# Choices of two against exp(0), the last result's tokens in a bank of their own, and two weighings of the last half by POOL

### What does this kernel compute?

```python
# per pixel x (32 channels), after its norm:
logits = x @ router_w + router_b          # 8 experts
p = softmax(logits)
top, idx = top_k(p, 2)                    # ties: the lower index
gate = top / sum(top)                     # 0 for the six others
out = sum_e gate_e * (x @ expert_w[e] + expert_b[e])
y = tokens_before + out
```

### What was edited?

The largest probability is found without a reduction: ScalarE computes exp(0) once (`top_value`), since the shifted largest logit is zero, and VectorE compares with it and multiplies by the tie ranks in one instruction. The tokens of the last result are put into bank 6 ahead of the result before it (`base`). In the last half experts 1 and 5 are evacuated by ScalarE and weighed by POOL, and each expert product waits for its own weighing. For the last two halves the last norm's scaling is in two parts with a wait each, and a small Exp follows the evacuation of the normed pixels.

```diff
--- before.py
+++ after.py
@@ -304,6 +304,8 @@
             t += apart * E1 + 1
 
             late = r == HB * (BLK - 1) - 1
+            if r == HB * BLK - 2:
+                at.append((LAST + 5 if late else t, "base", r + 1))
             at += [(LAST + 5 if late else t, "result", r), (LAST + 10 if late else t, "store", r)]
     at += [(beside(BEAT * BLK + 28), "last_in", 0), (DEFORM + 2 * HALF + 8, "biases", 0)]
     slots = [[] for _ in range(max(s for s, _, _ in at) + 1)]
@@ -314,6 +316,10 @@
 
 SLOTS = timetable()
 FILLS = 5
+SUMS = 6
+BY_POOL = (1, 5)
+SPLIT_FROM = HB * BLK - 2
+POOL_FROM = HB * BLK - 1
 SUMS_IN = {"even": 5, "odd": 6, "both": 7}
 
 
@@ -332,6 +338,8 @@
         for name, i in stages:
             if name in filling:
                 at = len(plan) % FILLS if slot < DEFORM else (2, 3, 7)[len(plan) % 3] if slot < LAST else (0, 1, 2, 3, 4, 5, 7)[len(plan) % 7]
+                if (name, i) == ("result", HB * BLK - 1):
+                    at = SUMS
                 plan.append(((name, i), at))
     return plan, front
 
@@ -352,6 +360,17 @@
 def by_act(v):
 
     return v >= XH * YB and v % 3 == 1
+
+
+def weighed(i):
+
+    q, e = divmod(i, E1)
+    late = max(0, q - POOL_FROM)
+    if q < POOL_FROM:
+        return False, i + 1
+    if e in BY_POOL:
+        return True, len(BY_POOL) * late + sum(k <= e for k in BY_POOL)
+    return False, E1 * POOL_FROM + (E1 - len(BY_POOL)) * late + sum(k not in BY_POOL for k in range(e + 1))
 
 
 def step_place(v):
@@ -385,6 +404,8 @@
         small = sb(ctx, "small", [P, SMALL_N])
         vec = sb(ctx, "vec", [P, 13])
         tok = sb(ctx, "tok", [TP, TOKS, C])
+        warm = sb(ctx, "warm", [TP, 2])
+        top_value = sb(ctx, "top_value", [TP, 1])
         lsum, lvar = (sb(ctx, n, [TP, TOKS]) for n in ("lsum", "lvar"))
         zb = sb(ctx, "zb", [TP, 32, C])
         halves16 = zb[:].rearrange("p s c -> p (s c)").bitcast(F16).rearrange("p (s i c) -> p s i c", s=32, i=2)
@@ -530,6 +551,8 @@
         mc3_ready, logit_ready, shifted_ready, rexp_ready, g16_ready, top_ready, g1t_ready = (
             sem(n) for n in ("mc3_ready", "logit_ready", "shifted_ready", "rexp_ready", "g16_ready", "top_ready", "g1t_ready"))
         bias_ready, gx_ready, y_ready = (sem(n) for n in ("bias_ready", "gx_ready", "y_ready"))
+        top_value_ready = sem("top_value_ready")
+        pool_gx_ready, front_normed, spread_out = sem("pool_gx_ready"), sem("front_normed"), sem("spread_out")
         xc_in = [sem(f"xc_in{i}") for i in range(2)]
 
         def fill_of(name, i):
@@ -662,6 +685,11 @@
                         hs = slice(h * SH3, (h + 1) * SH3)
                         ins = nc.gpsimd.tensor_tensor(q[:, hs].rearrange("p (m n) c -> p n m c", m=M4), z[:, hs].rearrange("p (n m) c -> p n m c", m=M4),
                                                       rec[:, hs, None].broadcast_to([TP, SH3, C]).rearrange("p (n m) c -> p n m c", m=M4), ALU.mult)
+                elif i == 3 and b >= SPLIT_FROM:
+                    front = M4 * M4 // 2
+                    nc.gpsimd.tensor_tensor(z[:, 0:front], z[:, 0:front], rec[:, 0:front, None].broadcast_to([TP, front, C]),
+                                            ALU.mult).then_inc(front_normed, 1)
+                    ins = nc.gpsimd.tensor_tensor(z[:, front:], z[:, front:], rec[:, front:, None].broadcast_to([TP, front, C]), ALU.mult)
                 else:
                     ins = nc.gpsimd.tensor_tensor(z, z, rec[:, :, None].broadcast_to(list(z.shape)), ALU.mult)
                 ins.then_inc(normed[i], 1)
@@ -730,7 +758,16 @@
             for q in range(2):
                 split_sums(q)
             products(2)
-            share = {"strips": strips, "split": rests, "whole": whole_rests, "clear": clear, "xsplit": lambda q: split_sums(q) if q >= 2 else None}
+            def weigh(i):
+
+                if not weighed(i)[0]:
+                    return
+                q, e = divmod(i, E1)
+                pool.wait_ge(spread_out, weighed(i)[1])
+                pool.wait_ge(xc_in[q % 2], 16 * M4 * (q // 2 + 1))
+                nc.gpsimd.tensor_tensor(gx[:, e], gx[:, e], xc[:, q % 2, e % M4], ALU.mult).then_inc(pool_gx_ready, 1)
+
+            share = {"spread": weigh, "strips": strips, "split": rests, "whole": whole_rests, "clear": clear, "xsplit": lambda q: split_sums(q) if q >= 2 else None}
             share |= {f"scale{i}": lambda b, i=i: ln_scale(i, b) for i in range(4)}
             for stages in SLOTS:
                 for name, i in stages:
@@ -1055,9 +1092,12 @@
 
                 g = b % 2
                 if i == 0:
+                    dve.wait_ge(top_value_ready, 1)
                     dve.wait_ge(rexp_ready, b + 1)
-                    largest(rl, g)
-                if i in (1, 4):
+                    step(nc.vector.scalar_tensor_tensor(rw[:, g], rl[:, g], top_value[:, 0:1], tie, ALU.is_ge, ALU.mult))
+                if i == 1:
+                    step(nc.vector.tensor_reduce(rmax2[:, g], rw[:, g], AX, ALU.max))
+                if i == 4:
                     rank(g)
                 if i == 2:
                     first(r1, g)
@@ -1083,6 +1123,8 @@
 
             def weigh(i):
 
+                if weighed(i)[0]:
+                    return
                 q, e = divmod(i, E1)
                 fl, n = fill_of("spread", i)
                 dve.wait_ge(filled, n)
@@ -1350,8 +1392,20 @@
                     act.wait_ge(filled, NUMBER["router", r - 2] + 1)
                     act.wait_ge(xc_in[r % 2], 16 * M4 * (r // 2))
                 evacuate("norm3", r, mc3[:, r % 2].rearrange("p n q -> p (n q)"), lambda fl: fl[:, 0:4 * TP], mc3_ready)
+                if r >= SPLIT_FROM:
+                    nc.scalar.activation(warm[:, r % 2:r % 2 + 1], const("eps5", TP), ACT.Exp)
+
+            def spread(i):
+
+                if not weighed(i)[0]:
+                    return
+                q, e = divmod(i, E1)
+                act.wait_ge(filled, NUMBER["result", q - 1] + 1)
+                evacuate("spread", i, gx[:, e], lambda fl: fl[:, 0:M4 * TP], spread_out)
 
             def router_exp(b):
+                if b == 0:
+                    nc.scalar.activation(top_value[:], const("eps5", TP), ACT.Exp, scale=0.0).then_inc(top_value_ready, 1)
                 act.wait_ge(shifted_ready, b + 1)
                 nc.scalar.activation(rl[:, b % 2], rl[:, b % 2], ACT.Exp).then_inc(rexp_ready, 1)
 
@@ -1365,7 +1419,8 @@
 
             share = {"norm0": images, "xsplit": high_sums, "kernel": high_kernel, "pairsum": high_pairs, "weights": split_weights, "even": even_sums, "norm1": pixels, "logits": logits, "exp": numerators, "gates_t": gates_by_token,
                      "pooled": pool_tokens, "hidden": hidden, "hidden_t": hidden_units, "high2": high_tokens, "norm2": last_norm_pixels, "affine": angles, "sine": sines, "places": hats,
-                     "split": highs, "whole": whole_highs, "norm3": last_pixels, "rexp": router_exp, "top_t": gates_by_channel, "store": result}
+                     "split": highs, "whole": whole_highs, "norm3": last_pixels, "rexp": router_exp, "top_t": gates_by_channel,
+                     "spread": spread, "store": result}
             share |= {f"square{i}": lambda b, i=i: ln_square(i, b) for i in range(4)}
             share |= {f"root{i}": lambda b, i=i: ln_root(i, b) for i in range(4)}
             for slot, stages in enumerate(SLOTS):
@@ -1395,6 +1450,9 @@
         def _(pe):
             def read_by(name, i):
 
+                if name == "spread":
+                    own, n = weighed(i)
+                    return spread_out if own else gx_ready, n
                 return {"norm0": xsum_ready, "kernel": wklo_ready, "pairsum": pairlo_ready, "conv_t": tok_conv, "norm1": mc2_ready,
                         "logits": lg_ready, "gates_t": gt_ready, "pooled": pooled_ready, "hidden": hidg_ready, "hidden_t": hid_ready,
                         "experts": eo_ready, "expert_t": bd_ready, "mix": tok_moe, "norm2": cg_ready, "affine": tanh_ready,
@@ -1689,8 +1747,11 @@
             def last_pixels(r):
 
                 to = fill("norm3", r)
-                pe.wait_ge(normed[3], r + 1)
                 for n in range(M4):
+                    if n == 0 and r >= SPLIT_FROM:
+                        pe.wait_ge(front_normed, r - SPLIT_FROM + 1)
+                    if n == (M4 // 2 if r >= SPLIT_FROM else 0):
+                        pe.wait_ge(normed[3], r + 1)
                     ins = nc.tensor.transpose(to[:, n * TP:(n + 1) * TP], z3[:, r % 2, n * M4:(n + 1) * M4].rearrange("p s c -> p (s c)"),
                                               ident[0:TP, 0:TP])
                 ins.then_inc(filled, 1)
@@ -1723,21 +1784,36 @@
                     half = slice(j * K3, (j + 1) * K3)
                     mm(to[j][:, 0:M4 * TP], spread[half, e + j], g1t[half, q % 2].rearrange("p n q -> p (n q)"), start=True, stop=True).then_inc(filled, 1)
 
-            def result(q):
```

(22 more changed lines are left out.)

### Where does the old version spend its time?

The page is one execution under the profiler, slowest core; times in us unless marked ns, Lnnn a source line. Parts: engine busy times, 40 slices in busy tenths (PEclk is TensorE's granted clock), DMA queues, the critical chain, the costliest instruction groups (busy, mean ns, idle before and its releaser), DMA issues.

```text
span 502.6 us, 17838 instructions
## 1 busy us (share of the span) xinstructions
PE 426.0 (85%) x7808; PEld 322.8 (64%) x7808; DVE 347.4 (69%) x645; ACT 252.2 (50%) x460; POOL 123.3 (25%) x119
## 2 busy tenths in 40 slices
PE   0367997999999759998999786999978999889566
PEld 0346764775766448876778675877866787667332
DVE  5987793727536536487539888847799586986883
ACT  6222344235585417866776576346743446444521
POOL 1281246011505400137105523004423021000100
PEclk9997998999999869998999899899988999999956
DMA  8300001000002500214102444001471001400320
GB/s 205 98 0 1 2 14 44 1 1 1 1 21 60 131 16 3 58 30 119 36 21 67 103 94 108 4 20 31 117 186 46 19 4 39 112 5 19 81 65 33
DMA packets 15223, 25.33 MB, mean 50 GB/s; under 512 B 2894, under 2 KB 12258, under 8 KB 15114
## 3 DMA queue, kind: packets, MB, share of 16 engines
q1 hardware_dynamic: 15146, 24.20, 19.4%
HBM read 4.92 MB, written 1.61 MB: 13 GB/s over the span
## 4 chain that ended last, share of the span: by engine, by line
PE 61%; DVE 23%; issue 6%; DMA 3%; ACT 3%; POOL 2%; SPq 1%; POOLq 0%; DVEq 0%; ACTq 0%
PE bank L1474 11%; PE bank L1628 8%; PE bank L1674 7%; PE bank L1649 7%; DVE sw L994 4%; PE bank L1596 3%; PE bank L1563 2%; PE bank L1741 2%; PE bank L1587 2%; DVE lsum L752 2%; DMA colhat<-angle 2%; PE bank L1724 2%; PE bank L1520 2%; DVE gx L1092 1%; DVE xn L756 1%
## 5 line engine op out<-in xcount | busy, mean ns | idle before, releaser
L994 DVE TENSOR_TENSOR sw<-bank,small 119x448 f32<-119x448 f32 x112 | 69.1, 618 | 37.2 <-PE bank L1628 36.1
L1649 PE MATMUL bank<-dconv_hi,cur 128*128 128x64 f16 (+1 forms) x784 | 70.3, 201 | 0.0
L1649 PE MATMUL bank<-dconv_lo,cur 128*128 128x64 f16 (+1 forms) x784 | 68.2, 201 | 0.0
L1628 PE MATMUL bank<-rows_dve,factor 128*128 128x112 f16 x448 | 43.7, 222 | 22.5 <-DVE sw L994 18.6
L1674 PE MATMUL bank<-sw,zw 119*32 119x56 f32 x3136 | 61.6, 220 | 0.0
L1329 ACT ACTIVATE zw<-bank 119x512 f32<-119x512 f32 x56 | 33.3, 594 | 56.2 <-PE bank L1649 56.0
L1649 PEld LDWEIGHTS bank<-dconv_hi,cur 128*128 128x128 f16 x784 | 60.1, 101 | 0.3 <-issue 0.2
L1322 ACT ACTIVATE sw<-bank 119x448 f32<-119x448 f32 x84 | 45.2, 538 | 26.6 <-PE bank L1628 26.6
L1649 PEld LDWEIGHTS bank<-dconv_lo,cur 128*128 128x128 f16 x784 | 57.6, 101 | 0.0
L1674 PEld LDWEIGHTS bank<-sw,zw 119*32 119x32 f32 x3136 | 46.2, 112 | 8.5 <-issue 3.6
L692 POOL COPY cur<-cg 128x578 f16<-128x578 f16 x48 | 30.4, 683 | 83.5 <-PE bank L1674 76.1
(11 more groups left out here) (193 smaller groups left out, 949.5 us busy)
## 6 DMA issues: line engine op xcount, KB each, us to landing
xc<-mc SPq DMA_DIRECT2D x32, 196.0 KB, 3.8
colhat<-angle SPq DMA_DIRECT2D x16, 343.0 KB
tok<-in_x SPq DMA_DIRECT2D x4, 392.0 KB
rows_dve<-whole_hi SPq DMA_DIRECT2D x16, 98.0 KB, 2.4
rows_dve<-whole_lo SPq DMA_DIRECT2D x16, 98.0 KB, 2.3
out<-yout SPq DMA_DIRECT2D x8, 196.0 KB, 1.9
rows_act<-whole_hi SPq DMA_DIRECT2D x16, 73.5 KB, 3.0
rows_act<-whole_lo SPq DMA_DIRECT2D x16, 73.5 KB, 2.4
```

What stands on the lines that cost most here:

```text
L994: nc.vector.tensor_tensor(sw[st % 2][:, u].rearrange("p t n a x -> p (t n a) x"), bank[n % 2][0:WIN, 0:size].rearrange("p (k x) -> p k x", ...
L1628: ins = mm(bank[n % 2][:, t * width:(t + 1) * width].rearrange("p (n a x) -> p n a x", n=M4, x=BW), factor[0:parts, u, t], src, start=True ...
L1649: ins = mm(to[:, :, pair * 2 * C:(pair + 1) * 2 * C], src, w[:, k:k + n], start=kk % ZSPLIT == 0 and pair == 0 and w is dconv_hi, stop=kk ...
```

### How fast was the old version?

| what | value |
| --- | --- |
| time, median of 3 (lowest to highest) | 507.64 us (507.05 to 508.57) |
| time of the profiled execution / its span | 504.42 us / 502.6 us |
| TensorE busy | 426.0 us, 85% |
| VectorE busy | 347.4 us, 69% |
| ScalarE busy | 252.2 us, 50% |
| POOL busy | 123.3 us, 25% |
| chain that ended last, by engine | PE 61%, DVE 23%, issue 6%, DMA 3%, ACT 3%, POOL 2% |
| granted TensorE clock, mean | 0.935 |

### Did it help?

The edit saved 1.2% of the run time.

| | before | changed |
| --- | --- | --- |
| median, beside each other the first time | 507.35 us (506.26 to 508.57, 4 runs) | 500.31 us (498.53 to 503.74, 4 runs) |
| ratio, 95% interval | | 0.988 (0.983 to 0.993) |
| profiled execution / its span | 504.42 / 502.6 us | 503.74 / 501.9 us |
| TensorE / VectorE / ScalarE / POOL busy | 426.0 / 347.4 / 252.2 / 123.3 us | 433.2 / 342.2 / 254.5 / 125.7 us |
| granted clock, mean | 0.935 | 0.927 |

The change is faster by 7.0 us by the medians. The two profiled executions differ by only 0.7 us, so they have to be read by stretches. TensorE sums the deformable part in bank 6, and ScalarE copies it out twelve times; these copies are marks that every profile has.

A forecast was written before the change was run, and what follows sets the result against it. The prediction had the change act on VectorE's eight choices and on the tail's chain across the engines. Its terms, 2.0 + 0.6 + 0.7 + 0.7 = 4.0 us, took 507.6 to 503.6; it predicted 503.7 us, range 501.6 to 506.0.

The forecast's parts named there:

- The last result's tokens ahead and two weighings off VectorE: Tail, last result: transposes go ahead into bank 6, two of eight weighings to ScalarE and POOL; products start 2.0 us sooner.
- both sides, TensorE's and VectorE's, must shrink for a gain: Tail, last result: TensorE's transposes (1.96 us) and VectorE's eight weighings (3.87 us) must both shrink before the expert products start sooner.
- The choice on the tail's chain: Tail: four steps from the first maximum to the second rank become two, at 0.32 us each; 0.6 us less.
- the reciprocal behind the previous choice: Tail, last norm: its reciprocal stands on VectorE behind the previous half's choice and comes some 0.4 us sooner.
- the scaling in two parts: Tail, last norm: half of POOL's 1.05 us scaling can overlap the transposes, about 0.3 us.
- The table load ahead gains nothing: Tail: the ScalarE table load moved ahead gains nothing, as VectorE is at the previous half's weighings by then.
- The transposes ahead could hold the products of the result before: Tail, rival: 2.0 us of transposes hold earlier products and gates; with POOL's slow weighing, 509.0 us; chance of slower 0.03.
- Six choices before the tail: Before the tail: VectorE gets back 3.8 us; TensorE waits 17.8 us for it there, so only 0.7 us comes through.

### Why the prediction had the direction and the tail right and the size too small

The kernel became 7.0 us faster by the medians, 507.35 to 500.31 us; the forecast was 4.0 us, 503.7 us (its own sum gives 503.6), with 501.6 as its lower end. TensorE sums the windows of the deformable part in bank 6 and ScalarE copies that bank out twelve times; the first and the last of these copies cut every profile into an opening, a middle of eleven stretches and a last stretch, the tail. The main cause, as forecast, is the tail: it took 36.0 and 35.4 us in two profiles of the kernel before and 32.5 and 31.7 us in two of the changed one, 3.6 us less on the means. What was missed lies in the middle, where the shorter choice of two (two steps fewer on VectorE, through the comparison with exp(0)) gave about 2 us and the forecast had 0.7. It is called the new choice here, the one before it the old.

- *The last result's tokens ahead and two weighings off VectorE: 2.0 us.* Right in size. From the first weighing of the last half to the end it was 9.8 and 9.7 us in the two profiles before and is 7.5 and 7.2 us. With the tokens put back late it was 9.4 us, some 2.0 us more than the mean of the changed kernel; with all eight weighings on VectorE it was 7.8 us, some 0.4 us more. The prediction also held that both sides, TensorE's and VectorE's, must shrink for a gain. That did not come out: with all eight weighings on VectorE, 3.88 us against 3.87 before, the products still started 1.73 us after the first weighing, as in the changed kernel, because each waits only for its own weighing. So the transposes are nearly all of this term and POOL's part is small; the single waits were not taken out by themselves. A weighing takes POOL 1.0 us and VectorE 0.48.
- *The choice on the tail's chain, 0.6 us, the reciprocal behind the previous choice, 0.4 us, and the scaling in two parts, 0.3 us.* Right as a sum, 1.3 us: from the last copy to the last half's first weighing it was 26.3 and 25.8 us and is 24.9 and 24.5 us. With the new choice alone in the kernel before, the last stretch was 34.6 us, 1.1 us less than the mean of 35.7. The scaling in two parts was not run by itself.
- *The table load ahead gains nothing.* The trace agrees: the exponential of the last half now begins 0.04 us after VectorE's shift has ended instead of 1.2 us, and VectorE is at the previous half's weighings until 485.4 us all the same.
- *The transposes ahead could hold the products of the result before.* They did not, by a margin of 0.33 us.
- *Six choices before the tail: TensorE waits 17.8 us for VectorE there, so only a part of the 3.8 us comes through, 0.7 us.* This step failed: the term was too small, it measured about 2.0 us, and it had no part for TensorE's clock. The middle took 237.9, 240.4 and 239.2 us in three profiles with the old choice (mean 239.2) and 236.0 to 238.3 us in five with the new one (mean 237.2). These ranges overlap; that the gain is real rests on the timed executions as well: with the new choice alone the kernel was 0.4 to 1.1% faster, 2 to 6 us, and only 1.1 us of that is in the tail, which leaves 1 to 5 us. The total of the waits was no measure of it: they are 18.1 us in the changed kernel's two profiles. On the means TensorE did the middle's instructions in 2.8 us less busy time (216.9 to 214.1 us), which is its rate, and was idle 0.8 us more (22.3 to 23.1).

The gain sits in three of the eleven stretches: the fourth, 18.1 to 16.9 us on the means, the ninth, 31.6 to 31.2, and the tenth, 16.4 to 15.3. The seventh went the other way, 16.4 to 16.9 us on the means and 17.8 and 17.9 us in two profiles; single other stretches moved either way, by up to 1.7 us against the old choice's mean. In the tenth most of the gain comes through TensorE's clock. With the old choice the granted clock fell to half rate there in two of three profiles, at 1.3 us each time; with the new one it stayed at full rate in all five; these are few profiles. The ninth ran at full rate in all eight profiles, so its 0.4 us is waiting alone. In the fourth, half rate was there in all three profiles with the old choice and in two of five with the new one, but most of that stretch's gain is not the clock. The first profile of the kernel before and the first of the changed one, whole stretch (busy times by engine, then granted clock, DMA share and GB/s), and behind them TensorE's first wait for VectorE in each, from the timeline:

```profile
309.58:327.43 17.85, 14.57 (x419) 12.28 (x420) 15.20 (x35) 6.99 (x15) 3.84 (x6) 0.90 0.01 3
312.44:329.21 16.77, 14.65 (x419) 12.18 (x420) 14.57 (x33) 6.99 (x15) 3.96 (x6) 0.90 0.01 3
```

```profile
310.75 0.38 PE L1628 MATMUL bank<-rows_dve,factor 128*128 128x112 f16 x4 [1.24 <-DVE sw L994]
312.93 0.38 PE L1686 MATMUL bank<-rows_dve,factor 128*128 128x112 f16 x4 [0.55 <-DVE sw L1031]
```

The granted clock and TensorE's busy time are the same, and the stretch is 1.1 us shorter, all of it in TensorE's idle time (3.28 to 2.12 us). The first wait, behind the choice's first steps on VectorE, is 0.8 to 1.2 us in the three profiles with the old choice and 0.4 to 0.7 us in the five with the new. Half rate cost the new choice there at most 0.5 us: 16.8 and 17.2 us with it, 16.7 to 16.9 without.

How the clock goes in the fourth stretch, in the first profile of the kernel before:

```profile
309.58:313.58 4.00, 1.52 (x36) 1.40 (x36) 3.83 (x9) 2.01 (x5) 3.84 (x6) 1.00 0.00 0
313.58:315.58 2.00, 1.21 (x42) 0.93 (x42) 1.83 (x7) 0.00 (x0) 0.00 (x0) 0.92 0.00 0
315.58:319.58 4.00, 4.00 (x86) 3.39 (x88) 3.51 (x9) 1.03 (x2) 0.00 (x0) 0.61 0.02 4
```

and in the second profile of the changed kernel:

```profile
309.35:313.35 4.00, 1.52 (x36) 1.40 (x36) 3.86 (x8) 2.00 (x5) 3.90 (x6) 1.00 0.02 4
313.35:315.35 2.00, 1.82 (x68) 1.36 (x69) 1.86 (x7) 0.00 (x0) 0.00 (x0) 1.00 0.00 0
315.35:319.35 4.00, 3.30 (x102) 2.69 (x105) 3.83 (x11) 1.19 (x3) 0.00 (x0) 1.00 0.02 4
```

After 4 us in which TensorE is mostly idle in both, it gets 1.82 instead of 1.21 us of work into the next 2 us. The clock then stays up, and it does 102 matmuls in 4 us, idle 0.7 us of them, where before it did 86 without a pause. The Trainium skill, in "TensorE: Matmul & The Clock Gate", Part 1, says that "the default state is throttled, and activity releases the throttle"; these rows agree so far as the clock of the kernel before fell, to 0.61, behind 4 us in which TensorE was busy for 1.52 us. But the changed kernel's second profile has the same 1.52 us and kept the full rate. Nor is it the 1.82 us behind them that decides: with all eight weighings on VectorE the same two windows held 1.52 and 1.81 us, and the clock fell to 0.50 in the next 2 us. What decides it in this stretch stays open.

The parts add up to the measured time within its interval. Timed alone, the new choice gave a ratio of 0.992 (0.989 to 0.996), about 4 us, and the rest of the change with the old choice 0.994 (0.990 to 0.998), about 3 us; the whole gave 0.988 and 0.986 in two comparisons. By stretches it is 3.6 us in the tail and 2.0 us in the middle, 5.6 us; the 1 to 2 us that are left to the 7.0 are within the interval of the ratio (0.983 to 0.993, 3.6 to 8.6 us) and have no stretch of their own. Of the 3.0 us by which the forecast fell short, the middle is thus 1.3 us, the tail 0.3 us (3.6 instead of 3.3), and the rest is not placed. Part of that rest is the median: over 23 executions of the kernel before and 6 of the changed one, timed together, the means are 507.0 and 500.6 us, 6.4 us apart. That the idle pieces of the old choice are what lowers the clock in the tenth stretch, and do not only go along with it, was not shown: no kernel was run that idles TensorE there by itself, and one profile with the same idle time kept the full rate.

### What carries over to other kernels?

Price a shorter chain on a feeding engine not only by the waits it shortens: the total of TensorE's waits for VectorE stayed at 18 us here while the middle became 2 us shorter. Look at the single stretches, each at its granted clock: in one the gain between two profiles was in the waits alone (1.1 us at an equal clock), in another mostly in the rate, where half rate cost 1.3 us in two of three profiles with the longer chain and in none of five with the shorter. Compare two versions by stretches between marks that both have, in more than one profile of each, because the opening, in which nothing was changed, moved by up to 4.5 us between profiles. Work that needs nothing from the last stage, such as the accumulation of tokens, can be put ahead into a bank of its own while the engine waits; what it must fit into is that wait (here with 0.33 us to spare). And where each product waits for its own operand, the operands need not all be ready sooner.

### What did the runs show of the hardware that was not expected?

The 3.3 us by which the changed kernel's first profile is longer in the opening begin among the matmuls from 25 us on. Those of 312 columns and the transposes beside them, in that profile:

```profile
26.40 0.51 PE L1532 MATMUL bank<-mc_hi,wk_hi 128*128 128x312 f16 x1
26.70 0.51 PE L1532 MATMUL bank<-mc_lo,wk_hi 128*128 128x312 f16 x1
27.00 0.52 PE L1532 MATMUL bank<-mc_hi,wk_lo 128*128 128x312 f16 x1
27.31 1.81 PE L1505 MATMUL bank<-ident,kpad 128*128 128x64 f32 x8
```

and in the second profile of the kernel before:

```profile
25.83 0.32 PE L1474 MATMUL bank<-mc_hi,wk_hi 128*128 128x312 f16 x1 [0.40 <-DVE mc_lo L771]
25.99 0.33 PE L1474 MATMUL bank<-mc_lo,wk_hi 128*128 128x312 f16 x1
26.15 0.33 PE L1474 MATMUL bank<-mc_hi,wk_lo 128*128 128x312 f16 x1
26.31 1.00 PE L1447 MATMUL bank<-ident,kpad 128*128 128x64 f32 x8
```

They follow each other at 0.30 us in the one and at 0.16 in the other, which is half rate against full rate, and it stays so until about 32.7 us. The last matmul of this first block begins at 36.2 us, where in the first profile of the kernel before it began at 33.1: 3.1 of the 3.3 us. The profile's clock column shows 1.00 for these microseconds in both, so here the rate at the start had to be read from the matmuls' spacing, not from that column.
